# Attention in 22 wider units, with the values of two units in one step over four column quarters

**Trace summary.** The page is one execution under the profiler, slowest core; times in us unless marked ns, Lnnn a source line. Parts: engine busy times, 40 slices in busy tenths (PEclk is TensorE's granted clock), DMA queues, the critical chain, the costliest instruction groups (busy, mean ns, idle before and its releaser), DMA issues.

```text
span 3558.2 us, 53657 instructions
## 1 busy us (share of the span) xinstructions
PE 3347.2 (94%) x16896; PEld 2053.1 (58%) x16896; DVE 2786.2 (78%) x7335; ACT 1076.4 (30%) x3401; POOL 1332.3 (37%) x1189
## 2 busy tenths in 40 slices
PE   8999999999899999999999998999989999899995
PEld 5774467744676446764477544775457744577432
DVE  2339888798877988779886897869888698886975
ACT  3541045311552015420164102641025410344111
POOL 3004642146322563126521265213643046430564
PEclk9999999999999999999999999989999999999998
DMA  3115632256223553236522374214743157331654
GB/s 124 36 38 182 229 122 96 70 195 223 92 94 103 195 197 90 82 113 213 191 86 74 128 259 153 76 70 157 261 136 98 43 182 250 115 118 41 197 169 122
DMA packets 204337, 482.35 MB, mean 136 GB/s; under 512 B 87953, under 2 KB 89361, under 8 KB 201969
## 3 DMA queue, kind: packets, MB, share of 16 engines
q0 software_dynamic: 150016, 281.21, 25.6%
q1 hardware_dynamic: 54000, 197.29, 15.5%
HBM read 734.14 MB, written 8.39 MB: 209 GB/s over the span
## 4 chain that ended last, share of the span: by engine, by line
PE 70%; DVE 17%; issue 6%; ACT 4%; POOL 2%; DMA 1%; SPq 0%; DVEq 0%; POOLq 0%; ACTq 0%
PE T L603 12%; PE S L614 11%; PE M L373 8%; PE M L603 6%; PE O L603 6%; DVE y L1064 5%; DVE rowsG L1017 4%; PE O L460 4%; PE T L445 4%; PE O L572 3%; PE S L542 2%; PE S L429 2%; PE T L558 2%; PE T L512 2%; PE S L431 1%
## 5 line engine op out<-in xcount | busy, mean ns | idle before, releaser
L1207 POOL DMA_INDIRECT rowsG<-table_dram,idx x1024 | 1131.5, 1105 | 1422.9 <-DVE y L1064 966.5
L1017 DVE CUSTOM_DVE_ANT_0 rowsG<-rowsG,x 128x512 f32<-128x512 f32 x1024 | 742.9, 767 | 82.5 <-DMA rowsG<-table_dram,idx 51.9
L1064 DVE SCALAR_TENSOR_TENSOR y<-rowsG,gvalid,y 128x512 f32<-128x512 f32 x944 | 718.6, 761 | 24.1
L714 ACT ACTIVATE pT<-T 128x512 f32<-128x512 f32 (+4 forms) x704 | 307.6, 486 | 587.0 <-PE T L445 246.7
L614 PE MATMUL S<-ring,qT 128*128 128x512 f32 x1024 | 461.8, 594 | 11.2 <-DVE qT L1103 11.0
L603 PE MATMUL T<-actT,ring 128*128 128x512 f32 x1024 | 450.7, 593 | 0.0
L614 PEld LDWEIGHTS S<-ring,qT 128*128 128x128 f32 x1024 | 193.4, 190 | 261.4 <-issue 236.3
L603 PEld LDWEIGHTS T<-actT,ring 128*128 128x128 f32 x1024 | 194.3, 190 | 241.7 <-issue 240.7
L897 DVE TENSOR_REDUCE nmax<-S 128x2 f32<-128x256 f32 (+3 forms) x256 | 209.8, 822 | 109.6 <-PE S L433 104.6
L745 ACT ACTIVATE vp<-S,nmax 128x512 f32<-128x512 f32 (+3 forms) x512 | 265.8, 530 | 96.9 <-DVE nmax L897 95.1
L1214 POOL DMA_DIRECT2D out_dram<-y x32 | 18.9, 594 | 651.9 <-DVE y L943 649.3
(11 more groups left out here) (156 smaller groups left out, 4783.8 us busy)
## 6 DMA issues: line engine op xcount, KB each, us to landing
ring<-pieces_dram SPq DMA_DIRECT2D x336, 512.0 KB, 4.7
rowsG<-table_dram,idx POOLq DMA_INDIRECT x1024, 4.7
xT<-x_feat_dram SPq DMA_DIRECT2D x8, 1024.0 KB, 8.6
xres<-x_tok_dram SPq DMA_DIRECT2D x8, 1024.0 KB, 11.6
out_dram<-y POOLq DMA_DIRECT2D x32, 256.0 KB, 3.4
ctxT<-ctx_feat_dram SPq DMA_DIRECT2D x8, 240.0 KB, 12.2
bo_all<-rows_dram SPq DMA_DIRECT2D x2, 256.0 KB, 5.7
cos<-consts_dram SPq DMA_DIRECT2D x1, 256.0 KB, 5.2
```

The lines of the kernel that those rows point to most:

```text
L714: return nc.scalar.activation(dst, src, ACT.Identity, bias=bias, scale=scale)
L1017: return v.tensor_tensor_reduce(out=rowsG[:, g % SLOTS, 0:D], in0=rowsG[:, g % SLOTS, 0:D], in1=x2[:, t, :], scale=1.0, scalar=0.0, op0=AL ...
L1064: ins = v.scalar_tensor_tensor(out=y3[:, t, :], in0=rowsG[:, g % SLOTS, D:EROW], scalar=gvalid[:, t, e:e + 1], in1=base, op0=ALU.mult, op1 ...
L1207: g.indirect_dma_start(out=rowsG[:, n % SLOTS, :], out_offset=None, in_=table, in_offset=bass.IndirectOffsetOnAxis(ap=idx[:, t, e:e + 1], ...
```

**Old kernel.**

| | before |
|---|---|
| time, median of 3 runs | 3565.18 us (3558.86 to 3568.36) |
| span of the profiled execution | 3558.2 us (the runs' own times go down to 3558.86 us) |
| TensorE matmul busy | 3347.2 us (94%), 16896 instructions |
| TensorE weight load busy | 2053.1 us (58%) |
| VectorE busy | 2786.2 us (78%) |
| ScalarE busy | 1076.4 us (30%) |
| GpSimd busy | 1332.3 us (37%) |
| chain that ended last | PE 70%, DVE 17%, issue 6%, ACT 4% |
| mean granted TensorE clock | 0.966 of full speed |

**Task.**

```python
q, k, v = heads(x @ Wq.T), heads(x @ Wk.T), heads(x @ Wv.T)
scores = einsum('bhqd,bhkd->bhqk', rope(q), rope(k)) / HD + add_mask     # causal, -10000
x = layernorm(x + merge(softmax(scores) @ v) @ Wo.T + bo)
scores = einsum('bhqd,bhkd->bhqk', heads(x @ Wq2.T + bq), heads(ctx @ Wk2.T + bk)) * HD ** -0.5
scores = where(arange(120)[None, :] <= arange(512)[:, None], scores, -inf)
x = layernorm(x + merge(softmax(scores) @ heads(ctx @ Wv2.T + bv)) @ Wo2.T + bo2)
experts = lookup(x)    # top 8 of the key pairs for each of 4 heads, rows gathered from two tables
x = layernorm(x + (silu(x @ Wg.T) * (x @ Wu.T)) @ Wd.T + experts)
```

**Patch.** The units of self-attention are now listed in `SELF_SETS`: for tile 0 two units with eight heads each (four chunks of the head dimension, two heads of each), for tile 1 four units with four heads, for tiles 2 and 3 eight units with two heads as before; 22 in all. In the units with several chunks the mask is laid first, by one matmul a bank; in the others it is added last, and scores are one matmul over all keys. The values of an even and an odd unit are one step, after the turn of the unit that follows the two, and go through the four column quarters in turn. Cross-attention lays its mask by one matmul a bank in the units of tile 0, and its values are one step per tile. The projections of V and the expert steps are placed anew, with the same number of steps in all.

```diff
-PAIRS = H // 2
-SELF_UNITS = TT * PAIRS
+
+
+SELF_SETS = [(t, tuple(range(c, c + n)), g) for t, n in ((0, 4), (1, 2), (2, 1), (3, 1))
+             for c in range(0, CC, n) for g in range(2)]
+SELF_UNITS = len(SELF_SETS)
+SELF_ENDS = [max(u for u, unit in enumerate(SELF_SETS) if unit[0] == t) + 1 for t in range(TT)]
 CROSS_UNITS = TT * 2
 UNITS = SELF_UNITS + CROSS_UNITS
+
+VALUES = UNITS // 2
+SELF_VALUES = SELF_UNITS // 2
+assert SELF_UNITS % 2 == 0 and all(e % 2 == 0 for e in SELF_ENDS)
+
+INVERT_AT = SELF_ENDS
+SPREAD_AT = [e + 1 for e in SELF_ENDS]
+OUT_AT = [5, 9, 17, 25]
+SUM_AT = [6, 10, 18, 26]
+NORM_AT = [7, 11, 19, 27]
+TURN_AT = [8, 12, 20]
 
...
-          + [0, 2, 2, 2, 2, 2, 2, 2]
-          + [1, 1, 1, 5, 0, 0, 1, 1]
-          + [1, 2, 2, 4, 0, 1, 2, 2]
-          + [2, 3, 3, 5, 0, 1, 3, 4]
+          + [4, 4]
+          + [2, 1, 3, 1]
+          + [2, 1, 2, 1, 3, 3, 3, 3]
+          + [2, 1, 3, 3, 3, 3, 5, 6]
...
-        maskh = sb("maskh", [P, P], F16)
+        maskh = sb("maskh", [P, 2, P], F16)
...
-        v_bank = lambda t: T[:, t] if t < 2 else M[:, :]
+        v_bank = lambda t: (T[:, 0], T[:, 1], M[:, :], O[:, :])[t]
...
             def self_scores(b, u):
-                t, p = divmod(u, PAIRS)
+                t, chunks, g = SELF_SETS[u]
                 width = (t + 1) * P
                 if u == 0:
                     pe.wait_ge(rope_ready, at(b, 8, 8))
                         pe.wait_ge(acc_taken, at(b, TT, 0))
                 if u >= 2:
                     pe.wait_ge(p_ready, at(b, UNITS, u - 1))
-                for hh in range(2):
-                    r = 64 * (p % 2) + 32 * hh
-                    q = qT[r:r + 32, p // 2, t * P:width]
-                    if t > 0:
-                        mm(S[u % 2][:, hh, 0:t * P], lhsT=q, rhs=kT[r:r + 32, p // 2, 0:t * P], start=True, stop=True)
-
-                    mm(S[u % 2][:, hh, t * P:width], lhsT=q, rhs=kT[r:r + 32, p // 2, t * P:width], start=True, stop=False)
-                for hh in range(2):
-                    last = mm(S[u % 2][:, hh, t * P:width], lhsT=identh[:, :], rhs=maskh[:, :], start=False, stop=True)
+                n = len(chunks)
+
+                def causal(hh, first):
+
+                    dst = S[u % 2][:, hh, 0:n * width].rearrange("p (c k) -> p c k", c=n)
+                    src = maskh[:, 1 - t * first:2, :].rearrange("p a k -> p (a k)")
+                    return mm(dst if first else dst[:, :, t * P:width], lhsT=identh[:, :],
+                              rhs=src.unsqueeze(1).to_broadcast([P, n, src.shape[1]]), start=first, stop=not first)
+
+                if n > 1:
+                    for hh in range(2):
+                        causal(hh, True)
+                for i, c in enumerate(chunks):
+                    for hh in range(2):
+                        r = 64 * g + 32 * hh
+                        last = mm(S[u % 2][:, hh, i * width:(i + 1) * width], lhsT=qT[r:r + 32, c, t * P:width],
+                                  rhs=kT[r:r + 32, c, 0:width], start=(n == 1), stop=(i == n - 1 and n > 1))
+                if n == 1:
+                    for hh in range(2):
+                        last = causal(hh, False)
                 last.then_inc(s_done, 1)
 
             def self_turn(b, u):
-                t = u // PAIRS
+                t, chunks, g = SELF_SETS[u]
                 pe.wait_ge(p_ready, at(b, UNITS, u + 1))
                 for hh in range(2):
                     if u == 0:
                         pe.wait_ge(v_ready, at(b, TT, hh + 1))
                     else:
                         pe.wait_ge(pt_ready, at(b, 2 * UNITS, 2 * (u - 1) + hh + 1))
-                    for k in range(t + 1):
+                    for k in range(len(chunks) * (t + 1)):
                         last = nc.tensor.transpose(T[:, hh, k * P:(k + 1) * P], prob[:, u % 2, hh, k * P:(k + 1) * P],
                                                    identf[:, :])
                     last.then_inc(t_done, 1)
 
-            def self_values(b, u):
-                t, p = divmod(u, PAIRS)
-                if p == 0:
-                    pe.wait_ge(v_ready, at(b, TT, t + 1))
-                if p == 0 and t > 0:
+            def self_values(b, m):
+                t, chunks, _ = SELF_SETS[2 * m]
+                if m == 0:
+                    pe.wait_ge(v_ready, at(b, TT, TT))
+                if t > 0 and 2 * m == SELF_ENDS[t - 1]:
                     pe.wait_ge(attn_ready, at(b, 8, t))
-                pe.wait_ge(pt_ready, at(b, 2 * UNITS, 2 * u + 2))
-                for k in range(t + 1):
-                    for hh in range(2):
-                        h = 2 * p + hh
-                        r = 64 * (p % 2) + 32 * hh
-                        last = mm(O[r:r + HD, (p // 2) * P:(p // 2 + 1) * P], lhsT=vtok[:, k, h * HD:(h + 1) * HD],
-                                  rhs=pT[:, u % 2, hh, k * P:(k + 1) * P], start=(k == 0), stop=(k == t))
+                pe.wait_ge(pt_ready, at(b, 2 * UNITS, 2 * (2 * m + 2)))
+                for i, c in enumerate(chunks):
+                    for k in range(t + 1):
+                        for q in range(4):
+                            h = 4 * c + q
+                            place = (i * (t + 1) + k) * P
+                            last = mm(O[HD * q:HD * (q + 1), c * P:(c + 1) * P], lhsT=vtok[:, k, h * HD:(h + 1) * HD],
+                                      rhs=pT[:, q // 2, q % 2, place:place + P], start=(k == 0), stop=(k == t))
                 last.then_inc(pv_done, 1)
 
...
+                if t == 0:
+                    for hh in range(2):
+                        mm(S[v % 2][:, hh, 0:CC * LKV].rearrange("p (c k) -> p c k", c=CC), lhsT=identb[:, :],
+                           rhs=maskb[:, :].unsqueeze(1).to_broadcast([P, CC, LKV]), start=True, stop=False)
...
-                                  rhs=k2T[r:r + 32, c, :], start=True, stop=(t > 0))
-                        if t == 0:
-                            last = mm(S[v % 2][:, hh, c * LKV:(c + 1) * LKV], lhsT=identb[:, :], rhs=maskb[:, :],
-                                      start=False, stop=True)
+                                  rhs=k2T[r:r + 32, c, :], start=(t > 0), stop=(t > 0 or c == CC - 1))
...
-            def cross_values(b, v):
-                g = v % 2
-                u = SELF_UNITS + v
-                if g == 0:
-                    pe.wait_ge(attn_ready, at(b, 8, TT + v // 2))
-                for hh in range(2):
-                    pe.wait_ge(pt_ready, at(b, 2 * UNITS, 2 * u + hh + 1))
-                    r = 64 * g + 32 * hh
-                    for c in range(CC):
-                        h = 4 * c + 2 * g + hh
-                        last = mm(O[r:r + HD, c * P:(c + 1) * P], lhsT=v2[0:LKV, h * HD:(h + 1) * HD],
-                                  rhs=pT[0:LKV, v % 2, hh, c * P:(c + 1) * P], start=True, stop=True)
+            def cross_values(b, m):
+                pe.wait_ge(attn_ready, at(b, 8, TT + m))
+                pe.wait_ge(pt_ready, at(b, 2 * UNITS, 2 * (SELF_UNITS + 2 * m + 2)))
+                for c in range(CC):
+                    for q in range(4):
+                        h = 4 * c + q
+                        last = mm(O[HD * q:HD * (q + 1), c * P:(c + 1) * P], lhsT=v2[0:LKV, h * HD:(h + 1) * HD],
+                                  rhs=pT[0:LKV, q // 2, q % 2, c * P:(c + 1) * P], start=True, stop=True)
                 last.then_inc(pv_done, 1)
 
...
-                for h in range(2):
-                    project_v(b, 0, h)
+                project_v(b, 0)
                 rotate_qk(b, 7)
-                for h in range(2):
-                    project_v(b, 1, h)
+                project_v(b, 1)
                 for u in range(SELF_END):
-                    tile, stage = divmod(u - PAIRS, PAIRS)
                     if u < SELF_UNITS:
                         self_scores(b, u)
-                    if u in (1, 2):
-                        project_v(b, 2, u - 1)
-                    if u in (4, 5):
-                        project_v(b, 3, u - 4)
-                    if u == SELF_UNITS:
-                        self_values(b, u - 2)
                     if 1 <= u <= SELF_UNITS:
                         self_turn(b, u - 1)
-                    if stage == 1 and tile >= 0:
-                        spread_sums(b, tile)
-                    if 2 <= u <= SELF_UNITS + 1 and u != SELF_UNITS:
-                        self_values(b, u - 2)
+                    if u < 2:
+                        project_v(b, 2 + u)
+                    if u in SPREAD_AT:
+                        spread_sums(b, SPREAD_AT.index(u))
+                    if 3 <= u <= SELF_UNITS + 1 and u % 2 == 1:
+                        self_values(b, u // 2 - 1)
                     if u == SELF_UNITS + 2:
                         project_k2(b)
-                    if stage == 3 and tile >= 0:
-                        project_out(b, tile)
-                    if stage == 6 and tile >= 0:
```

(94 more changed lines are left out.)

**Predicted.** TensorE was busy 94%, but a two-engine ring nearly paced self-attention's wide tiles. Per batch, -7 - 8 + 14 gave about -1, or -7 with quicker quarters; -3 times 8 batches, -25 us, gave 3540 us, range 3475 to 3605.

**Effect.** Run time went up by 2.5%.

| | before | changed |
|---|---|---|
| time, median of 4 runs | 3564.78 us | 3652.91 us (3651.07 to 3657.25) |
| ratio to before, 95% interval | | 1.0253 (1.0238 to 1.0267) |
| span of the profiled execution | 3558.2 us | 3655.6 us |
| TensorE matmul busy | 3347.2 us (94%) | 3241.7 us (89%) |
| mean granted TensorE clock | 0.966 | 0.926 |

TensorE lost 105.5 us of busy time (3347.2 - 3241.7), and the kernel became 88 us slower (3652.91 - 3564.78). Where that happened is read by stretches of the third sequence, cut at the first scores of each tile. First the view by windows of the kernel before: tiles 0, 1, 2 and 3 of self-attention, then the stretch from the context projection to the similarities. Columns are the window, its length, the busy time (and number) of TensorE matmuls, weight loads, VectorE, ScalarE, GpSimd, then the granted clock, DMA share and GB/s.

What follows compares the result with a forecast made beforehand.

Steps and rivals of the forecast that it cites:

- Tiles 2 and 3 are paced by a ring of TensorE and ScalarE, and the values now stand in it.: Self-attention's two wide tiles: nearly a two-engine ring, copies 3.24 us apart; values of two units now hold the third's copy.
- A pair of units of tile 3 goes from 6.5 to 8.8 us, less if four quarters run faster.: Self-attention, tile 3: values at 1.88 us plus the turn's second half add 2.3 us per pair, 6.5 to 8.8 us.
- All of tiles 1 to 3 together cost 14 us more per sequence, 5 of which the quicker quarters give back.: Self-attention, tiles 1 to 3: 14 us more per batch, partly hidden by output projections; quicker quarters return 5.
- Tile 0 saves 7 us.: Self-attention, tile 0: two units should need about 12 us instead of 19.2, so 7 us less per batch.
- Cross-attention saves 8 us.: Cross-attention: some 6 us less per batch from the masks, and perhaps 2 or 3 from column quarters in the values.
- The strongest way to slower was that the quarters gain nothing and the cross savings vanish in ScalarE's exponentials: +5 per sequence, 3605 us.: Self- and cross-attention: no gain from quarters, cross savings lost, +5 us per batch, 3605 us; slower by over 0.3%: 0.30.

**Why the prediction was wrong.**

The main cause of the slowdown is one order of issue on TensorE. The values of two units were put behind the turn (the transposes) of the third, and ScalarE's copy of that turn to SBUF has to wait until the values are done; behind the copy stand the exponentials, and behind these the next turn. This circle is called the ring below. ScalarE's copies waited 221.8 us for the values. With the values issued ahead of the turn and nothing else changed, the kernel took 3574.7 instead of 3652.9 us. The second cause is where VectorE's expert steps stand (the small steps of the lookups of the sequence before): 44 of self-attention's 59 stood in tiles 2 and 3, 35 before. With 10 of them moved away as well and the others spread anew it took 3488.0 us, 77 less than the 3564.8 of before; with the steps moved and the order kept, 3621.8. So the order is worth 78 us, or 134 once the steps are moved, and the steps 31, or 87 once the order is mended: each hides a part of the other, and no fixed share belongs to either. The wider units of tiles 0 and 1 need not make it slower, as the kernel of 3488.0 us has them too.

The prediction gave 3540 us, faster, in a range of 3475 to 3605. Its steps:

- *Tiles 2 and 3 are paced by a ring of TensorE and ScalarE, and the values now stand in it.* Right, and shown twice: by the order moved back, and in the kernel before, where one wait that puts the values of every unit into the ring cost 248 us.
- *A pair of units of tile 3 goes from 6.5 to 8.8 us, less if four quarters run faster.* They do: 32 instructions took 1.08 us and not 1.88, which would make it 8.0. A pair with VectorE's maxima in time and nearly all at the full clock took 8.1 us.
- *All of tiles 1 to 3 together cost 14 us more per sequence, 5 of which the quicker quarters give back.* This is the term that failed. In the third sequence the three tiles went from 82.8 to 107.2 us: 24.4, not 9. It priced the ring as if all else stayed, and the ring itself about right: the order moved back is worth 9.7 us per sequence with the steps as in the change (78 / 8) and 16.7 with them moved (134 / 8). The sum left out that nine more expert steps stood in tiles 2 and 3, though they were in the diff: maxima came late, and the pair after the one of 8.1 us took 10.1. It also left out that TensorE, which now waited up to 2.6 us at a turn, was granted less clock: 0.76 and 0.75 in tiles 2 and 3, where it had been 1.00. A turn of eight transposes then took up to 1.96 us, not 1.09, and it stands in the ring itself.
- *Tile 0 saves 7 us.* It saved 4.2 (19.19 to 14.96). TensorE had waited 7.0 us for VectorE ahead of it, before and after the change; the granted clock of the tile is 0.73 after it, and a projection of V that takes 3.62 us at full clock took 6.15. That is 2.5 of the 2.8 us that are missing.
- *Cross-attention saves 8 us.* The right mechanism, somewhat too large: with only that half of the change the kernel took 3518.6 us against 3561.4, 5.3 us less per sequence. The masks and the quarters were not run apart. For the masks, before, eight score pairs alternated with a mask each and started some 0.57 us apart, 4.5 us a unit at full clock; now two mask matmuls and 16 score instructions take 1.66 us, so 5.7 us less in the two masked units of a sequence. Values of two units took 3.06 us at full clock (twice 1.53) and now take 1.08, four times a sequence. TensorE thus lost more work than the kernel lost time; its waits for the exponentials of cross-attention rose from 29.1 to 65.2 us over the run. The Trainium skill, page "TensorEngine Tiling (Array Packing)", section "Key Properties", says that a change of tiling mode drains TensorE; the trace fits this, as 16 of these score instructions with no mask between them take 1.15 us, but it does not tell a drain from another price of the alternation.
- *The strongest way to slower was that the quarters gain nothing and the cross savings vanish in ScalarE's exponentials: +5 per sequence, 3605 us.* The quarters ran faster, and only a part of the cross savings was lost in waits for exponentials. The danger lay in the cost of tiles 1 to 3, which the prediction held at 9 to 14 us in every case. By its own terms this case is -7 for tile 0 and +14 for tiles 1 to 3, so +7 per sequence, or 3621 us and not 3605; and -1 with 5 us back is -6, not -7. Neither slip explains 3652.9 us.

The clock alone is not the cause. Over the profiled run its mean was 0.926 in the changed kernel and 0.929 with the order alone moved back, 78 us apart; in tiles 2 and 3 it was then still 0.83 and 0.77, and with both moved 0.89 and 1.00. But it carries a part of the price. In the third sequence's self-attention TensorE was busy for 101.7 us in the changed kernel and for 88.6 us with order and places moved, with the same matmuls; the 13 us between them go with more time at the lower of the two levels of its clock (1.2 and 2.4 GHz). How much of the 78 and 87 us goes by way of the clock stays open, as no run changed the clock alone; but in the kernel before with the ring put in, tile 2 kept a clock of 1.00 and grew from 26.2 to 32.9 us all the same.

**What to carry to other kernels.**

Before a step is moved or merged, follow its completion: if a copy that opens the next round waits for it, its whole duration stands in the ring, however much faster it has become; put it into the time in which its engine waits anyway, here ahead of the turn. And when waits are added, count what else shares the stretch: work of a third engine that had fitted between, and TensorE's clock, which fell in tiles 2 and 3 here once waits of up to 2.6 us stood in the rounds, and made these rounds slower still. A fall in an engine's busy time (here 105 us on TensorE) says nothing of the time until the chain of waits has been drawn anew.

**What the runs showed of the hardware.**

Four column quarters run f32 values 1.7 times as fast as two: 32 instructions of 128 columns took 1.88 us with two quarters in turn and 1.08 us with four. The Trainium skill, page "TensorE: Matmul & The Clock Gate", section "Part 3: Packing small matmuls — row/col tiling", gives 2.38 times for three column tiles over one; the trace agrees in kind, with two quarters against four.

TensorE's granted clock fell to 0.76 and 0.75 over tiles 2 and 3 of the changed kernel, in which no wait was longer than 2.62 us and the engine was busy for 30.49 of 38.38 us and 39.66 of 47.82 us; in the kernel before, busy for 25.31 of 26.23 and 33.54 of 35.03 us, it was 1.00 in the same tiles. The first slow row in tile 2 stood behind a wait of 2.57 us for VectorE (976.09 us), a slow turn in tile 3 behind one of 1.35 us (1014.68 us). Neither the busy share nor the longest wait tells by itself whether it falls: tile 1 of the changed kernel, busy for 16.58 of 21.01 us with waits up to 1.79 us, was at 1.00, and so was tile 3 with order and places moved, which had a wait of 2.23 us.
